# Middle stage between two attentions: another order of norms and rotations on VectorE, and of products on TensorE

### What does this kernel compute?

```python
x = _layernorm(x + attn0)                        # first norm, eps 1e-5
w_ternary = clip(round(weight / scale), -1, 1)   # scale = mean(abs(weight))
x = _layernorm(x + einsum('bsi,oi->bso', x, w_ternary * scale))   # second norm
q, k, v = split(x @ Wq + bq), split(x @ Wk + bk), split(x @ Wv + bv)
q, k = _rope(q), _rope(k)                        # x * cos + swapped(x) * sin
...
```

### What was edited?

VectorE's norms are cut into statistics and apply, and mv and sv have two buffers, one for each of the two norms. The order on VectorE in one group was: first norm of the next group, four rotations, v, second norm of the next group, low parts, the copy to x2. It becomes: two rotations, statistics of the next group's second norm, two rotations, its apply, v, statistics of the first norm of the group after next, low parts, its apply, the copy to x2. TensorE issued four q and k products, v, the front of the next group, and waited for xb at the head of the next; it becomes: two products, the next front, two products, v, the turn of the next xb. GpSimd takes the second norm's power between the two sums and the first norm's behind them; ScalarE copies x2T between the two high parts. The last two groups stand by themselves.

```diff
-    mv = sb("mvb", [P, GT, 2])
-    sv = sb("svb", [P, 3, GT])
+    mv = sb("mvb", [P, 2, GT, 2])
+    sv = sb("svb", [P, 2, 3, GT])
...
     # GpSimd
-            if not last:
-                deviation(2 * g + 2)
-            for k in range(2):
-                pool.wait_ge(rot_done, 4 * g + 2 * k + 2)
-                pool.wait_ge(lo_done, 2 * g)
-                pool.tensor_tensor(full[:, k, :], rot[:, k, 0, :], rot[:, k, 1, :], ALU.add).then_inc(full_done, 1)
-            if not last:
-                deviation(2 * g + 3)
+            whole(g, 0)
+            if left:
+                deviation(g + 1, 1)
+            whole(g, 1)
+            if left > 1:
+                deviation(g + 2, 0)
...
     # ScalarE
+            if left:
+                front(g + 1)
+            high(g, 0)
+            if left:
+                copy_x2(g + 1)
+            high(g, 1)
...
     # TensorE
-        def group(g, last=False):
-            pe.wait_ge(x2_done, g + 1)
+        def turn_x2(n):
+            pe.wait_ge(x2_done, n + 1)
             for k in range(GT):
                 mm = pe.transpose(ps[2][:, k * P:(k + 1) * P], xb[:, k, :], ident[:, :])
             mm.then_inc(x2_turned, 1)
+
+        def group(g, left=2):
             pe.wait_ge(x2T_done, g + 1)
             pe.wait_ge(rot_done, 4 * g)
             for k in range(4):
+                if left and k == 2:
+                    front(g + 1)
                 pe.matmul(ps[4 + k][:, :], wqk[:, k, :], x2T[:, :], start=True, stop=True).then_inc(qk_done, 1)
             pe.wait_ge(v_kept, g)
...
-            if not last:
-                front(g + 1)
+            if left:
+                turn_x2(g + 1)
...
     # VectorE
+        def group(g, left=2):
+            own = Tally(dve, dve_step, AHEAD + g * STEPS)
+            rotated(g, 0)
+            if left:
+                second_stats(g + 1, own)
+            rotated(g, 1)
+            if left:
+                second_apply(g + 1)
+            values(g)
+            if left > 1:
+                first_stats(g + 2, own)
+                assert own.n == STEPS, own.n
+            low(g)
+            if left > 1:
+                first_apply(g + 2)
+            if left:
+                keep(g + 1)
...
-        with dve.Fori(1, GROUPS - 1) as g:
+        with dve.Fori(1, GROUPS - 2) as g:
             group(g)
-        group(GROUPS - 1, True)
+        group(GROUPS - 2, 1)
+        group(GROUPS - 1, 0)
```

More of the change, by code:

```diff
@@ L860 @@
 PARTS = 2
[L863 to L876, removed]
 def between_attentions(nc, ctx, io, mid, res, x2, v1, parts_dram):
@@ L937, in between_attentions @@
     dve_step = sem("dve_step_b")
-    STEPS = 4
+    AHEAD, STEPS = 6, 4
     tables = [(cos1[:, :], io["cos1"]), (sin1[:, :], io["sin1"])]
@@ L966, in _, with deviation, whole @@
         pool.wait_ge(ones_done, 4)
-        def deviation(k):
+        def deviation(n, which):
+            k = 2 * n + which
             pool.wait_ge(var_done, k + 1)
-            pool_rsqrt(pool, sv[:, 1, :], mv[:, :, 1], eps[:, :], power[:, :], eps_added, k + 1).then_inc(dev_done, 1)
-        def group(g, last=False):
-            if not last:
-                deviation(2 * g + 2)
-            for k in range(2):
-                pool.wait_ge(rot_done, 4 * g + 2 * k + 2)
-                pool.wait_ge(lo_done, 2 * g)
-                pool.tensor_tensor(full[:, k, :], rot[:, k, 0, :], rot[:, k, 1, :], ALU.add).then_inc(full_done, 1)
-            if not last:
-                deviation(2 * g + 3)
-        deviation(0)
-        deviation(1)
+            pool_rsqrt(pool, sv[:, which, 1, :], mv[:, which, :, 1], eps[:, :], power[:, :], eps_added,
+                       k + 1).then_inc(dev_done, 1)
+        def whole(g, k):
+            pool.wait_ge(rot_done, 4 * g + 2 * k + 2)
+            pool.wait_ge(lo_done, 2 * g)
+            pool.tensor_tensor(full[:, k, :], rot[:, k, 0, :], rot[:, k, 1, :], ALU.add).then_inc(full_done, 1)
+        def group(g, left=2):
[5 more added lines that the diff above has]
+                deviation(g + 2, 0)
+        deviation(0, 0)
+        deviation(0, 1)
+        deviation(1, 0)
         group(0)
-        with pool.Fori(1, GROUPS - 1) as g:
+        with pool.Fori(1, GROUPS - 2) as g:
             group(g)
-        group(GROUPS - 1, True)
+        group(GROUPS - 2, 1)
+        group(GROUPS - 1, 0)
     @block.scalar
@@ L992, in front, with copy_x2, high @@
             act.activation(x1T[:, :], ps[0][:, :], ACT.Copy).then_inc(x1T_done, 1)
-        def group(g, last=False):
-            act.wait_ge(x2_turned, g + 1)
+        def copy_x2(n):
+            act.wait_ge(x2_turned, n + 1)
             act.activation(x2T[:, :], ps[2][:, :], ACT.Copy).then_inc(x2T_done, 1)
-            if not last:
+        def high(g, k):
+            act.wait_ge(full_done, 2 * g + k + 1)
+            act.wait_ge(stored[k], 16 * g)
+            act.activation(part[:, k, 0, :].bitcast(F32R), full[:, k, :], ACT.Copy).then_inc(hi_done, 1)
+        def group(g, left=2):
+            if left:
                 front(g + 1)
[L999 to L1002, removed]
+            high(g, 0)
+            if left:
+                copy_x2(g + 1)
+            high(g, 1)
         front(0)
+        copy_x2(0)
         group(0)
-        with act.Fori(1, GROUPS - 1) as g:
+        with act.Fori(1, GROUPS - 2) as g:
             group(g)
-        group(GROUPS - 1, True)
+        group(GROUPS - 2, 1)
+        group(GROUPS - 1, 0)
     @block.tensor
@@ L1041, in group @@
             mm.then_inc(v_done, 1)
-            if not last:
-                front(g + 1)
+            if left:
+                turn_x2(g + 1)
         front(0)
+        turn_x2(0)
         group(0)
-        with pe.Fori(1, GROUPS - 1) as g:
+        with pe.Fori(1, GROUPS - 2) as g:
             group(g)
-        group(GROUPS - 1, True)
+        group(GROUPS - 2, 1)
+        group(GROUPS - 1, 0)
     @block.vector
@@ L1066, in _, with statistics, first_stats, first_apply @@
         dve.tensor_copy(ternT[:, :], ps[1][:, 0:D]).then_inc(ternT_done, 1)
-        def first_norm(n, own):
+        def statistics(which, src, own):
+            for k in range(GT):
+                last = dve.bn_stats(st[:, k, :], src[:, k, :])
+            own.wait(own.done(last))
+            dve.memset(sv[:, which, 2, 0:1], 0.0)
+            for k in range(GT):
+                last = dve.bn_aggr(mv[:, which, k, :], st[:, k, :])
+            last.then_inc(var_done, 1)
+        def first_stats(n, own):
             own.wait(own.done(dve.tensor_tensor(xa[:, :, :], res[:, bass.ds(n * GT, GT), :],
                                                 bout[:, :].unsqueeze(1).to_broadcast([P, GT, D]), ALU.add)))
-            layernorm(own, xa, lambda k: x1[:, k, :], st, mv, sv[:, 1, :], sv[:, 2, :],
-                      var_done, dev_done, 2 * n + 1).then_inc(x1_done, 1)
-        def second_norm(n, own):
+            statistics(0, xa, own)
+        def first_apply(n):
+            dve.wait_ge(dev_done, 2 * n + 1)
+            for k in range(GT):
+                last = dve.tensor_scalar(x1[:, k, :], xa[:, k, :], mv[:, 0, k, 0:1], sv[:, 0, 1, k:k + 1],
+                                         ALU.subtract, ALU.mult)
+            last.then_inc(x1_done, 1)
+        def second_stats(n, own):
             dve.wait_ge(ffn_done, n + 1)
@@ L1078, in second_norm, with second_apply @@
                                                 x1[:, :, :], ALU.add)))
+            statistics(1, xf, own)
+        def second_apply(n):
+            dve.wait_ge(dev_done, 2 * n + 2)
             dve.wait_ge(x2_turned, n)
-            layernorm(own, xf, lambda k: xb[:, k, :], st, mv, sv[:, 1, :], sv[:, 2, :],
-                      var_done, dev_done, 2 * n + 2).then_inc(x2_done, 1)
-            assert own.n == STEPS, own.n
+            for k in range(GT):
+                last = dve.tensor_scalar(xb[:, k, :], xf[:, k, :], mv[:, 1, k, 0:1], sv[:, 1, 1, k:k + 1],
+                                         ALU.subtract, ALU.mult)
+            last.then_inc(x2_done, 1)
         def keep(n):
@@ L1086, in keep, with rotated, values @@
             dve.tensor_copy(x2[:, bass.ds(n * GT, GT), :], xb[:, :, :])
[L1088 to L1091, removed]
+        def rotated(g, k):
             half = bass.ds(g % 2 * GC, GC)
[L1093 to L1098, removed]
+            for c, table in enumerate((cos1, sin1)):
+                dve.wait_ge(qk_done, 4 * g + 2 * k + c + 1)
+                dve.wait_ge(full_done, 2 * g)
+                dve.scalar_tensor_tensor(rot[:, k, c, :], ps[4 + 2 * k + c][:, :], bqk[:, 2 * k + c:2 * k + c + 1],
+                                         table[:, half], ALU.add, ALU.mult).then_inc(rot_done, 1)
+        def values(g):
             dve.wait_ge(v_done, g + 1)
@@ L1103, in group, with low @@
                               ALU.add).then_inc(v_kept, 1)
-            if not last:
-                second_norm(g + 1, own)
+        def low(g):
             for k in range(2):
```

(18 more changed lines are left out.)

### What does the profiler show before the change?

How to read it: one execution, slowest core, us unless ns; L and a number is a source line. 1 busy time by engine, 2 the same in 40 slices (tenths; PEclk the granted TensorE clock), 3 DMA queues, 4 the chain that set the end, 5 groups by cost and what they waited for, 6 DMA issues and landing times. The chain is left out here.

```text
span 2486.4 us, 49941 instructions
## 1 busy us (share of the span) xinstructions
PE 2142.9 (86%) x15146; PEld 1446.4 (58%) x15146; DVE 1741.1 (70%) x4280; ACT 1272.5 (51%) x2668; POOL 1057.1 (43%) x1578
## 2 busy tenths in 40 slices
PE   3999999999999999999976559999999999996486
PEld 2777878778778788787753323333333333325354
DVE  3666766666666666676646668999998999935375
ACT  1555555555555555555531105676676676771143
POOL 3766666667666666676643311000000000004586
PEclk9999999999999999999976758999999999996599
DMA  4010110110101101111011141211211211003221
GB/s 131 25 47 24 45 46 23 46 41 27 46 23 46 46 23 46 37 31 46 23 61 51 67 69 30 30 19 25 29 19 22 33 19 19 1 1 128 68 62 42
DMA packets 102920, 100.43 MB, mean 40 GB/s; under 512 B 48309, under 2 KB 89144, under 8 KB 102176
## 3 DMA queue, kind: packets, MB, share of 16 engines
q1 hardware_dynamic: 98160, 87.60, 14.2%
q0 software_dynamic: 4656, 11.49, 1.5%
HBM read 48.53 MB, written 50.46 MB: 40 GB/s over the span
## 5 line engine op out<-in xcount | busy, mean ns | idle before, releaser
L1484 DVE TENSOR_REDUCE cmax<-ps_q 128x1 f32<-128x512 f32 x1024 | 640.1, 681 | 71.5 <-PE ps_q L1372 71.2
L1336 ACT ACTIVATE pT<-ps_t 128x1024 f32<-128x1024 f32 x512 | 495.9, 1023 | 291.1 <-PE ps_t L1389 291.1
L479 ACT ACTIVATE pr<-ps_s,nmax 128x320 f32<-128x320 f32 x512 | 265.1, 523 | 415.1 <-DVE nmax L768 414.2
L1372 PE MATMUL ps_q<-ka,qa 62*128 62x512 f32 x1024 | 396.7, 494 | 53.9 <-DMA ka<-parts_dram 26.8
L1372 PEld LDWEIGHTS ps_q<-ka,qa 62*128 62x128 f32 x1024 | 165.3, 191 | 390.5 <-DVE cmax L1484 329.0
L597 POOL TENSOR_SCALAR pr<-pr,prec 128x320 f32<-128x320 f32 x512 | 314.2, 625 | 0.0
L354 PE MATMUL ps_s<-KT,qT 128*128 (+1 forms) x2048 | 307.6, 276 | 0.0
L354 PEld LDWEIGHTS ps_s<-KT,qT 128*128 128x128 f32 x2048 | 282.9, 192 | 19.5 <-issue 13.0
L1304 POOL COPY vg<-v 128x36 f32<-128x36 f32 (+1 forms) x128 | 20.8, 218 | 624.0 <-PE ps_o L1400 623.7
L557 POOL TENSOR_TENSOR spare<-spare 128x1 f32<-128x1 f32 x321 | 104.9, 327 | 418.6 <-DVE prec L773 416.0
L1400 PE MATMUL ps_o<-pT,vg 128*32 128x512 f32 x2048 | 274.3, 608 | 0.5 <-ACT pT L1336 0.3
(11 more groups left out here) (245 smaller groups left out, 3405.2 us busy)
## 6 DMA issues: line engine op xcount, KB each, us to landing
rows_dram<-blank SPq DMA_DIRECT2D x32, 1032.0 KB, 5.6
gV<-gk_dram SPq DMA_DIRECT2D x66, 128.0 KB, 2.9
parts_dram<-part SPq DMA_DIRECT2D x16, 512.0 KB, 3.0
qa<-parts_dram SPq DMA_DIRECT2D x128, 64.0 KB
ka<-parts_dram SPq DMA_DIRECT2D x128, 64.0 KB
w<-in_w SPq DMA_DIRECT2D x2, 2048.0 KB, 10.3
xT<-in_xT SPq DMA_DIRECT2D x34, 64.0 KB, 4.7
b<-in_b SPq DMA_DIRECT2D x1, 2048.0 KB, 17.3
```

Source lines behind the costliest of these rows:

```text
L479: e = act.activation(pr[:, p % 2, a * KEYS:(a + 1) * KEYS], ps_s[p % 2][:, a, 0:KEYS], ACT.Exp, bias=nmax[:, p % 2, a:a + 1], scale=1.0, a ...
L1336: act.activation(pT[:, step % 2, 2 * k:2 * k + 2, :], ps_t[k][:, :, :], ACT.Exp, scale=SCALE1).then_inc(t_exp, 1)
L1372: pe.matmul(ps_q[bank(s, (kind, c))][:, :], qa[r, hg, a // 2, k * P:(k + 1) * P], ka[r, hg, a // 2, h * 512:(h + 1) * 512], start=True, st ...
L1484: dve.tensor_reduce(cmax[:, a, k, h:h + 1], ps_q[bank(s, (kind, c))][:, :], AX.X, ALU.max, negate=True).then_inc(unit_read, 1)
```

### How fast was the old version?

| | |
|---|---|
| median of 3 runs | 2488.61 us (2487.96 to 2489.99) |
| profiled execution | 2488.17 us, span 2486.4 us |
| busy over the whole span | PE 86%, VectorE 70%, ScalarE 51%, GpSimd 43% |
| middle stage | about 1291 to 1432 us of the span |
| six of its stretches, 1340 to 1435 us | granted TensorE clock 0.69 to 0.77 |

### Faster or slower?

The edit hardly moved the run time (-0.17%).

The changed kernel takes 2483.65 us (median of 14 runs, 2479.72 to 2486.94) beside 2488.07 us for the kernel before: a ratio of 0.9983, 95% interval 0.9975 to 0.9991, so 2 to 6 us faster. The profiled execution took 2483.89 us, its span is 2482.1 us.

A forecast was written before the change was run, and what follows sets the result against it. VectorE was taken to bound the turn; filling its waits saves 1.3 to 3.1 us a turn over about 6.5 turns, 9 to 20 us. With a 12.6 us turn, 17 us off gives 2471.5 us, range 2464 to 2481.

The forecast's parts named there:

- the wait of 1.41 us before xb: Middle stage, VectorE: waiting for GpSimd's power before xb, to be filled by rotations, v and low parts.
- the first two products: TensorE, middle stage: done by 3.8 us after the end of xb, at 0.94 us each.
- 12.2 us: Middle stage: forecast length of a new turn, supposing TensorE's high clock; before the change 15.25 us.
- xb takes 1.05: VectorE, end of the turn: xb lasts 1.05 us, after GpSimd's 1.4 us hidden under two rotations.
- 5.05 us from the end of xb to the end of x1: VectorE adds v, takes statistics, low parts and x1 in 5.05 us.
- The second norm's power: GpSimd's 1.4 us before xb runs under two VectorE rotations of equal length.
- mostly the high level: TensorE's clock in the turn: expected mostly high, as the longest idle time would be under 2 us.
- 2.48 was counted: TensorE's front starts with x1 and needs 2.48 us, ending at 7.6 us after xb.
- the front near 3.9: Low-clock case on TensorE: front near 3.9 us, ending at 9.0 us after xb.
- The 1.56 us a product: Low-clock case on TensorE: each product takes 1.56 us, the last ending at 12.1 us.
- the forecast's own sum for the low clock: Turn at TensorE's low clock: front ends at 9.0, last product at 12.1, xb at 13.9 us.
- The floor: VectorE's work alone, 11.1 us a turn, sets a floor near 2462 us for the kernel.

The follow-up runs named there:

- the five other kernels: Changed kernel with sum behind xb, v behind statistics, added products, sum and v moved, or all three: 2480.95, 2477.16, 2479.07, 2467.61, 2465.11 us.

### Why was the prediction wrong?

The forecast was 2471.5 us, 17 us less than before; 2483.65 us was measured, 4.4 us less. The direction was right, and so was most of the picture: VectorE's chain sets the turn, the wait of 1.41 us before xb went away, and the first two products are done before VectorE needs them.

**What failed is the price of VectorE's and GpSimd's operations once they run side by side.** A turn is the loop's work on one group, from one xf to the next. The forecast added up 12.2 us for it (and took 12.6, for a little loss in the handovers) with "xb takes 1.05", and with 5.05 us from the end of xb to the end of x1, in which GpSimd's power for x1 lay under VectorE's low parts at no cost. These prices came from rows in which the other engine happened to be idle. The change makes the two engines overlap, and they delayed each other: xb took 2.05 us beside GpSimd's sum, and the power for x1 took 1.88 us (0.55 + 1.33) beside VectorE's low parts in place of 1.21, so that 0.90 us of waiting stayed before x1. The second norm's power, which was put under two rotations, did stay hidden. With GpSimd's sum moved behind xb and v moved so that the power starts beside it, and nothing else altered, the turn fell from 14.64 to 12.41 us and the kernel from 2483.65 to 2467.61 us. That is the main cause. That the overlap itself costs, and not the place in the order, is shown by moving the sum alone: xb went back to 1.12 us, but xa's add, which then met the sum, rose from 0.67 to 1.53 us, and the turn did not fall (14.91 us, with a front that was 0.29 us slower on average).

The Trainium skill, page "SBUF — State Buffer", section "Who interferes with whom", describes this: VectorE and GpSimd share a pair of SBUF ports; a VectorE operation with two inputs in SBUF contends with a GpSimd operation that reads SBUF; one in a two-port mode, which tensor_scalar can enter, contends with GpSimd; and whichever issues first blocks the other. On what meets what the traces agree: xb (tensor_scalar; in which mode it ran no trace shows) stretched from 0.33 to 1.31 us in one operation, xa's add (two SBUF inputs) by 0.86 us, v (one of its inputs in PSUM) not at all, and the sum by 0.23 us once xa's add came 0.32 us ahead of it. On who comes first they agree there, but not where the starts are close: with v moved alone xb's record begins 0.06 us ahead of the sum's, and yet xb took 2.17 us and the sum its 1.26.

**The clock was the second step that failed, with a smaller part.** The forecast counted on mostly the high level because TensorE's longest idle time would be under 2 us. In five of the changed kernel's six turns it was 2.31 to 2.98 us. In the other it was 1.92 us, and that turn had the lowest granted clock of the six, 0.67, so an idle time under 2 us did not bring the high level either. Busy time by stretches of that turn, and then TensorE's timeline in it:

```profile
1350.14:1364.81 14.67, 11.06 (x33) 5.59 (x33) 11.68 (x36) 1.71 (x3) 5.63 (x6) 0.67 0.19 71
...
1356.10 0.94 PE L1033 MATMUL psb<-ident_mid,xb 128*128 128x128 f32 x4 [1.92 <-DVE xb L1107]
1357.81 3.77 PE L1042 MATMUL psb<-x2T,wqk_mid 128*128 128x512 f32 x4 [0.77 <-ACT x2T L988]
```

Over the six turns the granted clock was 0.75, and the front (from the start of x1's turn on TensorE to xf) took 3.30 us on average where 2.48 was counted. With products added that nothing reads, the clock rose to 0.90, the front took 2.53 to 2.54 us in five turns of six and the turn fell by 0.67 us; on top of the two moved operations the added products brought 0.46 us more. Of the two terms that were priced for the low clock, the front near 3.9 is what the slow turns show (3.91 us). The 1.56 us a product is not: it is 6.23 / 4, from a row over which the granted clock was 0.59, so a mean of both levels. In a stretch at the low level (1357.81 to 1361.60, granted 0.50) two products took 3.77 us, 1.88 each. With that, the forecast's own sum for the low clock is about 15.2 us in place of 13.9, an estimate from these rows.

Three terms close the sum: 12.2 us, and 1.0 for xb, 0.7 for the way to x1 (5.72 us in one turn, where 5.05 was counted), 0.8 for the front, is 14.7; 14.64 was measured. The floor was taken from 11.1 us of VectorE's work a turn, which was read over a stretch of 16.00 us; per turn it was 10.93 us before, and 11.69 in the changed kernel, where the stretched operations count as busy. With the sum and v moved and the products added, the turn is 11.95 us.

**The end of the stage was not priced.** The gain was spread over about 6.5 turns. In the traces six turns gained 4.33 us and the first 0.86, but the way from the last xf to the second attention's first product grew by 2.67 us. Half of that, 1.36 us, is inside the stage (16.62 us from the last xf to the stage's last VectorE operation before, 17.98 after), and it is mostly the same collision: the last xb ended 5.96 us behind xf in place of 4.53, because it took 2.05 us beside the sum and the rotation ahead of it waited 0.59 us for its product on TensorE. With the sum and v moved it ended 4.54 us behind xf and the stretch took 16.56 us. The other half, 1.31 us, lies between the stage's last VectorE operation and the next stage's first product (23.77 us before, 25.08 after, 24.67 to 24.98 in the five other kernels). Of it 1.16 us comes behind the issue of the second attention's first load (18.11 us to the first product before, 19.27 after, 18.84 to 19.15 in the others); what makes it was not tried and stays open.

### What carries over to other kernels?

A duration read from a trace holds for the company in which the operation ran. Before work of VectorE is slid under work of GpSimd, look which operations will meet, what each reads, and which of the two lies on the chain: put VectorE's operations that read PSUM beside GpSimd's work, and let the one that can afford it come clearly second (here the add kept its time with 0.32 us of lead, xb did not with 0.06). And a collision that is moved has to be followed to where it goes next.

### What did the runs show of the hardware?

- One operation of 128x128 on xb, 0.33 us alone, lasted up to 1.31 us beside a GpSimd sum of 128x512 (1.43 with v moved alone); the sum itself stayed at 1.26 to 1.30 us. When xa's add came 0.32 us ahead, the sum lasted 1.50 us and the add 0.69.
- The batch-norm statistics (0.87 us for four), the rotations and v were not stretched beside GpSimd's sum.
- A GpSimd power of 128x4 that had begun 0.14 us before the low parts held up neither itself (1.01 us) nor them (1.28 us for two, 1.28 to 1.29 in the kernel before with GpSimd idle), while add and power begun beside them, behind the first low part, were stretched by 0.35 and 0.32 us. The Trainium skill, "SBUF — State Buffer", section "Terms", has the shared port pair held for the full instruction. Here the measurement differs and decides: this small power did not hold the low parts up at all.
- TensorE's clock fell to its low level in a turn with no idle time above 2.02 us (sum and v moved: 0.68 granted over that turn, 0.50 from 1363.88 to 1367.45, a front of 3.86 us, two products in 3.77 us in place of 1.88). It stood at 0.99 over six turns with the sum and v moved and products added that nothing reads, where the longest idle time was 0.97 us.
